# Latents attending to a context: context loaded a second time with its features on partitions, its layer norm folded into the key and value weights

## The diff under test

The host also passes each batch's context transposed (`ctx_t`, features on partitions). It is loaded unnormed and split directly. The gain, the mean and part of the bias are folded into the projection weights: each weight row is multiplied by its gain, and the mean over the features of each weighted column is taken off; the reciprocal deviation of each token multiplies keys (as a row spread over the partitions through DRAM) and values (one number a partition). The bias's part is moved into the queries, the latent shift and one more row of the values. The statistics are still taken from the row layout. In the loop VectorE's order changes as well.

```diff
-                e.activation(qk_stage[i][:, :, 0, :], blocks(psum[:, bank, :], LQ), ACT.Copy, scale=DH ** -0.5)
+                e.activation(qk_stage[i][:, :, 0, :], blocks(psum[:, bank, :], LQ), ACT.Identity, bias=shift_q[:, n:n + 1])
...
             def first_queries():
+                    for n in range(C):          # for each c: 16 in all
+                        m = e.matmul(psum[:, shift_bank, n * C + c:n * C + c + 1], w_raw[:, c, n * P:(n + 1) * P], cols[:, 1, c:c + 1], start=True, stop=True)
...
-            def transpose_z(b, c):
-                on.wait_ge(z_normed, CS * (b + 1))
-                bank = claim(("z", b, c))
-                transposes(bank, [ctx_in[b % 2][:, k, c * P:(c + 1) * P] for k in range(CS)]).then_inc(filled[bank])
+            def weight_means(part):
+                mm3(e, psum[0:2, bank, :], lambda c: (gb_hi[:, :, c], gb_lo[:, :, c]),
+                    lambda c: (wkv_hi[:, c, cs], wkv_lo[:, c, cs]), range(C)).then_inc(filled[bank])
...
             def project_k(b, n):
                 on.wait_ge(z_split, C * (b + 1))
+                on.wait_ge(wz_lo_split, C)
...
             def scores(b, n):
-                on.wait_ge(drained[took["k", b, n][0]], took["k", b, n][1])
+                on.wait_ge(k_split, C * b + n + 1)
...
# TensorE, order of the prologue and of a slot
             for n in range(C):
                 latent_key(0, n)
+            weight_means(0)
...
             for k in range(4):
                 latent_value(0, k)
+            weight_means(1)
...
             for n in range(C):
-                transpose_z(0, n)
                 latent_value(1, n)
...
-                    if nxt and slot >= 4:
-                        transpose_z(b + 1, slot - 4)
...
# VectorE
+            def scale_k(b, n):
+                on.wait_ge(rstd_row_landed, 16 * (b + 1))
+                e.tensor_tensor(k_full[n % 2][:, :], psum[:, bank, :], rstd_row[:, :], ALU.mult).then_inc(drained[bank])
             def lo_of_k(b, n):
-                split_lo(psum[:, bank, :], k_hi[:, n, context_keys], k_lo[:, n, context_keys], k_hi_done, ..., drained[bank])
+                split_lo(k_full[n % 2][:, :], k_hi[:, n, context_keys], k_lo[:, n, context_keys], k_hi_done, ..., k_split)
-            def normalise(b):                    # statistics, then four times normal(), z_normed
+            def batch_stats(b):                  # statistics only
...
+            def fold_weight(part, c):
+                e.scalar_tensor_tensor(out=wkv_raw[:, c, cs], in0=wkv_raw[:, c, cs], scalar=cols[:, 0, c:c + 1],
+                                       in1=mean_all[:, cs], op0=ALU.mult, op1=ALU.subtract).then_inc(w_folded)
+            def lo_of_folded(part, c):
+                split_lo(wkv_raw[:, c, cs], wkv_hi[:, c, cs], wkv_lo[:, c, cs], wz_hi_split, C * part + c + 1, wz_lo_split)
...
                 for slot in range(8):
-                    if old and slot == 0:
-                        normalise_p(b - 1, 3)
-                    if cur and slot >= 5:
-                        normalise_p(b, slot - 5)
-                    if cur and slot == 2:
+                    if cur and slot == 0:
                         mask_row(b)
                     if cur and slot >= 4:
                         largest(b, slot - 4)
+                    if old and slot == 0:
+                        normalise_p(b - 1, 3)
+                    if cur and slot >= 5:
+                        normalise_p(b, slot - 5)
+                    # first two steps of the weights' quantisation, then
+                        lo_of_weight(turned)     # of the slot before
+                    # the other two steps, then
+                    if cur and 1 <= slot < 5:
+                        lo_of_k(b, slot - 1)
                     if nxt and slot >= 4:
                         lo_of_z(b + 1, slot - 4)
-                    advance(norm, (2, 3, 2, 9)[slot] if slot < 4 else 0)
-                    # all steps of the weights' quantisation
+                    if slot < 5:
+                        advance(stats, 1)
                     if cur and slot < 4:
-                        lo_of_k(b, slot)
+                        scale_k(b, slot)
...
# ScalarE
             def hi_of_z(b, c):
-                e.activation(z_full[j][:, :], psum[:, bank, :], ACT.Identity, bias=cols[:, 1, c:c + 1], scale=cols[:, 0, c:c + 1])
-                e.activation(z_hi[i][:, c, :], psum[:, bank, :], ACT.Identity, bias=cols[:, 1, c:c + 1], scale=cols[:, 0, c:c + 1])
+                on.wait_ge(ctx_t_landed, 16 * (b + 1))
+                copy(z_hi[i][:, c, :], ctx_t[:, c, :], z_hi_done)
             def hi_of_k(b, n):
-                copy(k_hi[:, n, context_keys], psum[:, bank, :], k_hi_done)
+                copy(k_hi[:, n, context_keys], k_full[n % 2][:, :], k_hi_done)      # waits for scale_k
             def copy_v(b, k):
-                copy(v_sb[b % 2][:, k, :], psum[:, bank, :], drained[bank])
+                e.activation(v_sb[b % 2][:, k, :], psum[:, bank, :], ACT.Identity, scale=rstd_b[:, b % 2, k:k + 1])
...
-                    if nxt and slot >= 4:
-                        hi_of_z(b + 1, slot - 4)
                     if cur and slot >= 4:
                         exponent(b, slot - 4)
+                    if nxt and slot >= 4:
+                        hi_of_z(b + 1, slot - 4)
...
# SyncE, the loop's queue
+                    if b + 2 < NB and slot == 4:
+                        load_rows(b + 2)
+                    if b + 1 < NB and slot == 4:
+                        spill_rstd(b + 1)        # 512 numbers to DRAM
+                    if b + 1 < NB and slot == 5:
+                        spread_rstd(b + 1)       # and back, to all partitions
+                    if b + 2 < NB and slot == 7:
+                        load_columns(b + 2)      # ctx_t, 1 MB, waits for z_split of b + 1
```

More of the change, by code:

```diff
@@ L216, in perceiver @@
         small_b = ln_small(ctx, "b", CS)
+        rstd_b = sb(ctx, "rstd_b", [P, 2, CS])
+        early = ExitStack()
+        wkv_raw = sb(early, "wkv_raw", [P, C, 2 * D])
+        early.close()
+        sb(early, "w_out_place", [P, C, D])
+        w_out_raw = sb(early, "w_out_raw", [P, C, D])
+        early.close()
         stage_b = ExitStack()
@@ L238, in perceiver @@
         small_a = [ln_small(stage_a, f"a{i}", 4) for i in range(2)]
+        gb_hi, gb_lo = (sb(stage_a, "a_gb_" + n, [P, 2, C], F32R) for n in ("hi", "lo"))
+        gb = sb(stage_a, "a_gb", [P, 2, C])
+        shift_l = sb(stage_a, "a_shift_l", [P, C])
+        shift_q = sb(stage_a, "a_shift_q", [P, C])
         stage_a.close()
-        ctx_in = [sb(stage_b, f"ctx{i}", [P, CS, D]) for i in range(2)]
-        z_full = [sb(stage_b, f"zfull{i}", [P, S]) for i in range(2)]
+        ctx_in = sb(stage_b, "ctx", [P, CS, D])
+        ctx_t = sb(stage_b, "ctxT", [P, C, S])
+        k_full = [sb(stage_b, f"kfull{i}", [P, S]) for i in range(2)]
         z_hi = [sb(stage_b, f"zT_hi{i}", [P, C, S], F32R) for i in range(2)]
@@ new lines, in lo_of_k @@
+            def lo_of_k(b, n):
+                split_lo(k_full[n % 2][:, :], k_hi[:, n, context_keys], k_lo[:, n, context_keys], k_hi_done, C * b + n + 1, k_split)
+            def batch_stats(b):
+                stats, mv, ve, rstd = small_b
+                on.wait_ge(ctx_landed, 16 * (b + 1))
+                for i in range(CS + 1):
+                    if i:
+                        on.wait_ge(dve_chain.sem, at)
+                        e.bn_aggr(mv[:, i - 1, :], stats[:, i - 1, :]).then_inc(dve_chain.up())
+                    if i < CS:
+                        small_stats(ctx_in[:, i, :], i, small_b)
+                        at = dve_chain.value
+                        yield
+                on.wait_ge(dve_chain.sem, dve_chain.value)
+                if b:
+                    on.wait_ge(b_rstd_ready, b)
+                e.tensor_scalar(ve[:, :], mv[:, :, 1], EPS_LN, None, ALU.add).then_inc(b_ve_ready)
+                yield
@@ L1194, in vector_program @@
                 lo_of_latents(1, n)
-            split_lo(w_raw[:, :, :], w_out_hi[:, :, :], w_out_lo[:, :, :], w_hi_split, 3, w_lo_split)
             on.wait_ge(ln_lo_done, 2 * C)
             e.memset(mask_bias[:, :], 0.0).then_inc(b_zeroed)
-            advance(normalise(0), 1000)
+            for c in range(C):
+                fold_weight(0, c)
+            advance(batch_stats(0), 1000)
             for n in range(C):
                 lo_of_query(1, n)
+            for c in range(C):
+                fold_weight(1, c)
             for n in range(C):
                 lo_of_latent_key(1, n)
+            for c in range(C):
+                lo_of_folded(0, c)
+            for n in range(C):
+                lo_of_z(0, n)
             for i in (0, 2):
@@ L1205, in vector_program @@
             zero_pack(0)
-            for n in range(C):
-                taken(("q", 1, 3))
-                lo_of_z(0, n)
+            for c in range(C):
+                lo_of_folded(1, c)
```

(152 more changed lines are left out.)

120 lines of the change are left out of this document (81 added, 39 removed).

## What the kernel has to compute

```python
# x: latents, 16 batches of 64 rows of 512; ctx: 16 batches of 512 rows of 512
latents = layernorm(x)
xn = ln(ctx) * g_x + b_x                 # (ctx - mean) / sqrt(var + 1e-5)
l  = ln(latents) * g_l + b_l
q  = (l @ w_q) * 64 ** -0.5
k, v = split(concat([xn, l], 1) @ w_kv)  # 8 heads of 64; 576 keys a batch
p  = softmax(where(mask, q @ k.T, -max)) # mask on the 512 context keys
x  = x + ln((p @ v) @ w_out) * g_o + b_o
x  = x + differential_attention(layernorm(x))
x  = x + fp4_feed_forward(layernorm(x))
```

## The kernel as it stood

| | us | share of the span |
|---|---|---|
| median of 3 runs (1002.32 to 1004.76) | 1002.65 | |
| the profiled execution | 1003.12 | |
| its span | 1001.3 | |
| TensorE matmuls busy | 970.2 | 97% |
| VectorE busy | 792.9 | 79% |
| ScalarE busy | 442.9 | 44% |
| GpSimd busy | 144.5 | 14% |
| chain that ended last: TensorE | | 86% |
| chain: VectorE, ScalarE, issue, DMA | | 7%, 4%, 2%, 1% |

### Its profile

One profiled execution on the slowest core, in us unless ns is written; L12 is line 12 of the kernel. 1 busy time (PEld: TensorE's weight loads), 2 busy tenths in 40 slices (PEclk: granted clock), 3 DMA queues, 4 the chain that ended last, 5 costly groups with the idle time before them and its releaser, 6 DMA issues.

```text
span 1001.3 us, 16863 instructions
## 1 busy us (share of the span) xinstructions
PE 970.2 (97%) x6564; PEld 797.3 (80%) x6564; DVE 792.9 (79%) x1695; ACT 442.9 (44%) x834; POOL 144.5 (14%) x163
## 2 busy tenths in 40 slices
PE   4999999999999999999999999999999999999997
PEld 4887888788888888888888888887767678888885
DVE  6555589799798887997987984478888688999985
ACT  4533664465365465456446545433423332222221
POOL 1320001211211211211210211022323000000000
PEclk9999999999999999999999999999999999999999
DMA  6866324432442342442442345051000730000000
GB/s 218 252 193 199 88 67 114 133 105 88 119 134 77 101 135 77 114 132 64 126 130 79 90 120 179 1 184 60 1 2 26 288 151 11 11 11 11 11 11 22
DMA packets 72495, 98.52 MB, mean 98 GB/s; under 512 B 38368, under 2 KB 47200, under 8 KB 70112
## 3 DMA queue, kind: packets, MB, share of 16 engines
q1 hardware_dynamic: 64480, 71.75, 24.0%
q0 software_dynamic: 7360, 24.65, 8.0%
q10 hardware_dynamic: 576, 1.05, 0.3%
HBM read 67.54 MB, written 29.88 MB: 97 GB/s over the span
## 4 chain that ended last, share of the span: by engine, by line
PE 86%; DVE 7%; ACT 4%; issue 2%; DMA 1%; POOL 0%; SPq 0%; DVEq 0%; ACTq 0%
PE ps_banks L146 21%; PE ps_banks L148 20%; PE ps_banks L147 20%; PE ps_banks L435 9%; PE ps_banks L541 4%; PE ps_banks L622 3%; PE ps_banks L689 2%; PE ps_banks L690 2%; PE ps_banks L691 2%; PE ps_banks L462 1%; ACT sb_v L1332 1%; PE ps_banks L587 1%; PE ps_banks L605 1%; DMA sb_a_x<-in_x 1%; DVE sb_probs L878 1%
## 5 line engine op out<-in xcount | busy, mean ns | idle before, releaser
L1332 ACT ACTIVATE sb_kT_hi<-ps_banks 128x512 fp32r<-128x512 f32 x64 | 38.3, 598 | 155.2 <-PE ps_banks L148 155.2
L146 PE MATMUL ps_banks<-sb_zT_hi,sb_wkv_hi 128*128 128x512 f32 x256 | 106.0, 414 | 0.0
L146 PE MATMUL ps_banks<-sb_wkv_hi,sb_zT_hi 128*128 128x512 f32 x256 | 104.7, 409 | 0.0
L148 PE MATMUL ps_banks<-sb_wkv_hi,sb_zT_lo 128*128 128x512 f32 x256 | 100.4, 392 | 0.0
L148 PE MATMUL ps_banks<-sb_zT_hi,sb_wkv_lo 128*128 128x512 f32 x256 | 100.3, 392 | 0.0
L147 PE MATMUL ps_banks<-sb_zT_lo,sb_wkv_hi 128*128 128x512 f32 x256 | 99.9, 390 | 0.0
L147 PE MATMUL ps_banks<-sb_wkv_lo,sb_zT_hi 128*128 128x512 f32 x256 | 99.9, 390 | 0.0
L146 PE MATMUL ps_banks<-sb_wgu,sb_z_hi 128*128 128x512 f32 (+1 forms) x192 | 73.8, 384 | 0.0
L147 PE MATMUL ps_banks<-sb_wgu,sb_z_hi 128*128 128x512 f32 (+1 forms) x192 | 72.1, 376 | 0.0
L148 PE MATMUL ps_banks<-sb_wgu,sb_z_lo 128*128 128x512 f32 (+1 forms) x192 | 72.0, 375 | 0.0
L878 DVE CUSTOM_DVE_ANT_0 sb_probs<-ps_banks,sb_maskbias 128x576 f32<-128x576 f32 x64 | 48.1, 751 | 25.4 <-PE ps_banks L148 25.4
(11 more groups left out here) (249 smaller groups left out, 2483.5 us busy)
## 6 DMA issues: line engine op xcount, KB each, us to landing
sb_ctx<-in_ctx SPq DMA_DIRECT2D x16, 1024.0 KB, 6.2
sb_wgu<-scratch_wgu SPq DMA_DIRECT2D x8, 1024.0 KB, 9.9
scratch_wgu<-sb_w_hi POOLq DMA_DIRECT2D x22, 256.0 KB, 2.9
scratch_wgu<-sb_w_lo POOLq DMA_DIRECT2D x22, 256.0 KB, 3.2
sb_wdn<-scratch_wdn SPq DMA_DIRECT2D x2, 2816.0 KB, 9.4
scratch_q<-sb_a_qk POOLq DMA_DIRECT2D x8, 512.0 KB, 6.0
sb_qpack<-scratch_q SPq DMA_DIRECT2D x32, 128.0 KB, 5.7
sb_wgu<-scratch_wgu SPq DMA_DIRECT2D x4, 768.0 KB, 9.6
```

The source lines that it names most:

```text
L146: e.matmul(o, wh, xh, start=i == 0, stop=False)
L148: m = e.matmul(o, wl, xh, start=False, stop=i == n - 1)
L1332: e.activation(dst, src, ACT.Identity).then_inc(done)
```

## A guess before measuring

TensorE was taken to bound the batch loop, VectorE close behind. Transposes removed -25.5, weight means +5.5, one-column matmuls +1, VectorE and late low part +6 sum to -13, so 989.5 us; range 979 to 1002.

## On the chip

The kernel needs nearly the same time, 0.38% less.

| | before | after |
|---|---|---|
| median of 10 runs each, us | 1004.35 | 1000.45 |
| lowest to highest, us | 1002.32 to 1004.76 | 996.96 to 1003.41 |
| ratio, 95% interval | | 0.9962 [0.9948, 0.9977] |
| span of the profiled execution, us | 1001.3 | 1000.1 |
| TensorE / VectorE busy, us | 970.2 / 792.9 | 957.7 / 803.3 |

The kernel became faster by 0.38%, 3.9 us. The forecast was 989.5 us with a range that began at 979 and ended at 1002: the direction held and the median lies in the range, but the gain is under a third of the 13 us forecast.

A forecast was written before the change was run, and what follows sets the result against it.

The forecast's parts named there:

- The step that failed: In the batch loop, the token scales' way through DRAM has over two slots; no time was added for it.
- Transposes off TensorE: In the loop, one group of four transposes fewer in each of 64 slots saves 23 to 28 us in all.
- Prologue: Ahead of the loop, 24 weight-mean matmuls add 5.5 us and 16 one-column matmuls about 1 us where not hidden.
- allowance: In the loop, VectorE sometimes pacing and the late low part in slot 7 cost 0.4 us a batch, 6 us.
- The rival: VectorE's slot 7 tail or late scale row stalls key projections 2 us a batch, 32 us: 1015 us; chance slower 0.12.
- Traffic: Across the kernel, 16 MB more of DMA fit into engines busy 0.4 of the time; no time was added.

## Afterwards

### Why the prediction was right in direction and wrong in size

**Main cause.** Most of the change's gain was given back by one 2 KB transfer a batch: the store of the 512 token scales, transposed on the way, in 512 pieces of 4 bytes. With this store alone cut into 128 pieces of 16 bytes, and all other work and traffic as in the changed kernel, the time was 983.1 us against 1000.45, 17.3 us less. Leaving the whole trip of the scales through DRAM out after the first batch gave 984.05 us, no better: it is the 4-byte store that costs, not the trip. In the changed kernel the load that reads the scales back could be issued 9.4 to 13.2 us after the store (15.2 in the first batch), with 16-byte pieces after 3.6 to 5.1 us (9.8 in the first). What hung behind it was of two kinds. GpSimd's stores of weights were held up: ScalarE waited for them eight times, 30.5 us in all, against once for 0.3 us with 16-byte pieces. One of them waited 11.0 us to be issued, which reached TensorE as one stall of 8.0 us. And the row of scales landed late, so that VectorE, with a slack of 1.1 us in 31.9 in every second batch, waited for it in seven batches for 0.5 to 2.6 us. Beside the stall, the batches with an even number took 0.3 to 2.2 us more than without the trip, 7.4 us in six; how that splits between the late row and the late weight stores was not tried.

**The step that failed** is that the scales' way through DRAM "has over two slots" and so costs nothing (a slot is an eighth of a batch, 4.5 us). The time it has was counted, the time it takes was not. In one batch the trace has 15.2 us for it, from the store's issue to the first multiplication that waits, and it took 16.2 us, of which the store of single elements 12.0. That the added 16 MB fit into DMA engines busy 0.4 of the time held only once that store was in larger pieces. The measured share of the DMA engines rose to 0.64 in the loop at 147 GB/s, and was 0.52 at 146 GB/s with the larger pieces (a share counts packets that overlap more than once; in one stretch of 4 us it stands at 1.20): 15 stores with 384 packets fewer each freed 0.12 of 523 us on 16 engines, which makes, as an estimate, 0.17 us of one engine a packet. Over the whole kernel it was 91,993 packets against 85,849, 6,144 fewer, just 16 stores times 384. The Trainium skill, DMA: Bandwidth & Descriptors, section Rules for kernel authors, says that a strided last dimension lowers to one descriptor per element and should be rearranged to be contiguous; by the packet counts the trace agrees.

**Transposes off TensorE: right.** 0.36 to 0.44 us a group was forecast, 23 to 28 us in all. Sixty groups put back into the kernel without the trip cost 25.1 us, 0.42 each.

**Prologue: under-sized.** The forecast added 6.5 us ahead of the loop, 5.5 for the weight means and 1 for 16 one-column matmuls, and saved 1.8 by four groups of transposes, so 4.7 net. The first context key projection started at 94.6 us instead of 86.5, 8.1 later; 4.5 + 5.5 - 1.8 = 8.2 us account for it. The weight means cost their 5.5 us, 24 steps of 0.23. The 16 one-column matmuls moved the end of the first queries from 28.4 to 32.9 us, 4.5 us. The timeline lists each of them as two, so that a row of x8 is four of them, which run ahead of each quarter of the queries. They took 0.94 to 1.87 us a row (start, duration, in the kernel after):

```profile
14.50 1.87 PE L487 MATMUL ps_banks<-sb_cols,sb_a_w_raw 128*128 128x1 f32 x8 [0.23 <-ACT sb_a_lnT L1439]
...
21.50 1.31 PE L487 MATMUL ps_banks<-sb_cols,sb_a_w_raw 128*128 128x1 f32 x8
...
25.51 0.95 PE L487 MATMUL ps_banks<-sb_cols,sb_a_w_raw 128*128 128x1 f32 x8
...
29.18 0.94 PE L487 MATMUL ps_banks<-sb_cols,sb_a_w_raw 128*128 128x1 f32 x8
```

Not all of the 4.5 us is the matmuls' own. A row of the short kind moves the next matmul by 0.81 us, so all sixteen cost 3.2 us at least, three times the 1 us of the forecast; the two long rows stand where TensorE's other matmuls go in steps of 0.43 us instead of 0.23. The kernel before has such slow steps there too, 7 against 11. In the traces of the changed kernel and its six edits, which all do this work alike, the first queries ended at 29.5 to 32.9 us, so the kernel after shows the longest. This part was read from traces and not tried by itself.

**VectorE: price right, allowance too large for the plain case.** The scaling was priced at 0.67 us and took 0.674. For it and for the low parts at the end of slot 7, 6 us were allowed; with 16-byte pieces the 14 batches from the mark of batch 1 to that of batch 15 took 474.8 us against 499.7 before the change, 1.78 us a batch less, which is the whole price of four groups of transposes (1.67 us) and a little more. So VectorE as changed just kept up. Over all 15 intervals the loop then gained 27.3 us and the part ahead of it lost 8.4. How near the edge it was, a strided read of the row showed: 24 us more work on VectorE brought the time back from 983.1 to 1000.95 us, 17.8 us.

**The rival** was named in the right place, "the late scale row", at 2 us a batch; it came to about 1 us in every second batch (7.4 us in six), with a stall beside it that was not foreseen: the same store holding up GpSimd's stores.

**Traffic: partly.** With the transposed context loaded only once and the 4-byte store left, the time was 992.3 us, 8.2 less. But with 16-byte pieces the kernel carried all of it at 983.1 us. The traffic raised the price of the slow store.

**Where the stall struck** is a fixed place in the program. In the traces of the kernel before, of the changed one and of its six edits alike, GpSimd waits to issue just two of its 84 transfers, the 48th and the 80th. The 48th waited 2.7 us before the change, 11.0 us in the changed kernel, 9.5 us with the transposed context loaded once, and 2.9 to 3.7 us wherever the 4-byte store was in larger pieces or left out. What these two transfers wait for, the profile does not name. How long the stall was in the other runs, whose times spread over 6.5 us (4.6 with 16-byte pieces, 2.4 before the change), stays open.

### What to carry to other kernels

Price a transfer by its pieces, not by its bytes: 2 KB a batch in 4-byte pieces cost 17 us here, while 16 MB of added loads left the loop its whole gain once those pieces were larger, and the small pieces held up GpSimd's transfers, not only their own reader. When work is taken off the engine that sets the pace, look at how much idle time the next one has in the fullest stretch: here it was 1.1 of 31.9 us, and an input that came 1 us late was not hidden. In an experiment that swaps a layout, check the duration of whoever reads it; here the first repair, larger pieces with a strided read, hid its own success.

### What the runs showed of the hardware

- A VectorE multiply of 128x512 float32, PSUM by SBUF, took 674 ns with the SBUF operand contiguous and 1054 ns with it read in steps of 16 bytes (output and PSUM operand were then given in blocks of 128, in the same order). The Trainium skill, VectorE: DVE Perf Modes, section Mode 1× (REGULAR) — the baseline, says of this mode that "fp32, weird strides, PSUM operands — all work". They work here too, but not at the same speed: that form of the multiply took 0.38 us more.
- GpSimd's issue of its 48th transfer waited 11.04 us where another engine's store of 512 pieces of 4 bytes was under way, 3.71 us with 128 pieces of 16 bytes, and 2.66 us in the kernel before, which has no such store. Of its other transfers only the 80th waited so; two others were issued 1.9 and 2.6 us behind such a 4-byte store in batch 4 without this wait.
- In the 8 us stall TensorE's granted clock fell from full to the 1.2 GHz level, in the kernel after, while the engine was idle; the first matmuls behind it ran in steps of 0.43 us instead of 0.23, as the stretches and the chain show (length, busy times, clock before the last two columns; start and length of a piece of the chain):

```profile
369.00:373.00 4.00, 0.54 (x20) 0.40 (x14) 0.00 (x0) 0.00 (x0) 0.14 (x1) 1.00 0.89 239
373.00:377.00 4.00, 0.00 (x0) 0.00 (x0) 0.32 (x1) 0.95 (x2) 0.00 (x0) 0.60 1.20 311
377.00:381.00 4.00, 3.48 (x12) 2.99 (x13) 3.83 (x9) 1.55 (x5) 2.04 (x3) 0.54 0.71 176
```

```profile
379.24 0.43 PE ps_banks L147
...
381.33 0.23 PE ps_banks L147
```
